# The receptance product of the next sequence, moved behind two groups of transposes in TensorE's order

## The chip, the cores and the metric

The kernel runs on one core of one Trainium2 chip. Its time is that of the device in microseconds (us). Five engines matter: TensorE (PE, with its weight loads shown as PEld), VectorE (DVE), ScalarE (ACT), GpSimd (POOL) and SyncE (SP, which only issues transfers). Each engine works through its own list of instructions in order and waits on semaphores that the others raise.

## The reference

Inputs are 8 sequences of 512 tokens with 256 channels. After a normalisation, two branches are added to the input: an RWKV layer and a mixture of 16 experts (each expert takes its 256 best tokens by router logit). Only the RWKV layer is touched here:

```
x  = ln1(xn)
xm = x*time_mix + shifted(x)*(1-time_mix) + ...        # attention mix, "xm1"
k, v, r = exp(min(xm@Wk.T, 60)), xm@Wv.T, xm@Wr.T      # key, value, receptance
x  = x + (sigmoid(r) * wkv(k, v)) @ Wo.T               # wkv: a scan over the 512 tokens
x  = ln2(x)                                            # "x3" by channels, "z2" before gain and bias
xm = mix(x)                                            # "xm2"
x  = x + sigmoid(xm@Fr.T) * (relu(xm@Fk.T)**2 @ Fv.T)  # "x4" is the second summand
```

## The kernel before

A first stage normalises all eight sequences and computes the router's logits. The middle stage goes through the RWKV layer sequence by sequence, 128 channels to a partition block (CC = 2 blocks), and runs the search for the experts' thresholds beside it. The last stage runs the sixteen experts.

The middle stage is a software pipeline of seven passes b = 1 to 7, written out by hand: each engine has a function `one(b, k)` with its share of pass b, and semaphores join them. In pass b TensorE does the feed-forward products of sequence b-1 (`ffn(b-1)`), the attention output of sequence b, the last feed-forward products of b-1, and the key, receptance and value products of sequence b+1. Passes 1 to 6 have such a next sequence (`more`); pass 7 has none.

Products in float32 are made from a high and a low part. `project` (L781) does one 256 by 256 projection of 512 tokens: 8 matmuls on the high part (L788, L789), then a wait for the low part and 4 more (L793). `key` writes the PSUM pair K_, `receptance` R_, `value` O_.

What each engine does behind the key product, in its own order, in passes 1 to 6:

- TensorE: `key(b+1)`, `receptance(b+1)`, `x4_tokens(b-1)` (16 transposes, L884 and L885, into O_; waits for x4_ready), `z2_channels(b)` (8 transposes, L892, into V_; waits for z2_ready), `total` (L779, sums the search's counts; waits for clamp_ready and cnt_ready), `value(b+1)` (waits for out_ready), then in the next pass `ffn(b)`: its first projection Fr into R_ waits for th_ready, xm2_ready (high part, block by block) and xm2_lo (low part), then come eight slices f with a `total` behind f = 1, 2, 4 and 6.
- ScalarE: `norm2(b)` writes z2 (L616, four instructions), takes the exponential of the key (L594), waits for the z2 transposes and writes x3 and its mixed form (L624, L625, L627); then `receptance(b+1)` waits for the receptance product and takes its tanh (L599); then `xm2_high(b)` rounds the two blocks of xm2 (L584, twice).
- VectorE: moments of sequence b (`norm2`, with `ffn_end(b-1)` in it, L1236, which raises x4_ready), the key's clamp (L1157), a count of the search (L1131), `ffn_out(b-1)` (L1241, reads O_ behind the x4 transposes and raises out_ready), `mix2(b)` (L1266 behind the z2 transposes, then L1150, L1152, L1153 write xm2), a decision of the search (`decide`, L1139, behind `total`), the scan of the keys (L1160, twice), and, once the value product is there, `wkv(b+1)` with further counts and decisions.
- GpSimd: `xm2_low(b)` subtracts the rounded from the full xm2 (L445, twice) and raises xm2_lo.

ScalarE's part of a pass, as far as the order matters:

```python
                ffn(b - 1, between)
                if more:
                    xm1_high(b + 1)
                norm2(b, b + 1 if more else None)
                if more:
                    receptance(b + 1)
                xm2_high(b)
```

Of the kernel before, what the change touches and what calls it, by code (L numbers as in the profile page):

```python
# [52 lines left out]
def build(nc, x, params, w_proj, w_fk, w_fv, router_w, router_b, fc1, fc1_b, fc2, fc2_b, const, bits_i, bits_f, out):  # L53
# [5 lines left out]
    with ctx:  # L59
# [235 lines left out]
        def after(eng, signal, value):  # L295

            if not (isinstance(value, int) and value <= 0):
                eng.wait_ge(signal, value)
# [31 lines left out]
        def last_of(i, n):  # L330
            return isinstance(i, int) and i == n - 1
# [424 lines left out]
        def _(pe):  # L756
# [21 lines left out]
            def total(o):  # L778
                return M.matmul(o, cst[:, BLOCK:BLOCK + P], cnt[:, 0:1], start=True, stop=True)  # L779

            def project(w, x_h, x_l, pair, ready, lo_ready, count, sig, per_chunk=True):  # L781

                for m in range(CC):
                    o = slice(m * P, (m + 1) * P)
                    for c in range(CC):
                        if m == 0:
                            pe.wait_ge(ready, count - (CC - 1 - c if per_chunk else 0))
                        M.matmul(pair[:, m, :], wproj_h[:, w, c, o], x_h[:, c, :], start=(c == 0), stop=False)  # L788
                        M.matmul(pair[:, m, :], wproj_l[:, w, c, o], x_h[:, c, :], start=False, stop=False)  # L789
                pe.wait_ge(lo_ready, count)  # L790
                for m in range(CC):
                    for c in range(CC):
                        last = M.matmul(pair[:, m, :], wproj_h[:, w, c, m * P:(m + 1) * P], x_l[:, c, :], start=False, stop=(c == CC - 1))  # L793
                last.then_inc(sig, 1)

            def key(b):
                after(pe, relu_done, HF * (b - 1))
                project(0, xm1_h, xm1_l, K_, xm1_ready, xm1_lo, CC * (b + 1), k_done)

            def receptance(b):  # L800
                after(pe, thf_ready, b - 1)
                project(2, xm1_h, xm1_l, R_, xm1_ready, xm1_lo, CC * (b + 1), r_done)

            def value(b):
                after(pe, out_ready, b - 1)
                project(1, xm1_h, xm1_l, O_, xm1_ready, xm1_lo, CC * (b + 1), v_done)

            def hidden_out(b, f):
                pe.wait_ge(hh_ready, b * HF + f + 1)
                for m in range(CC):  # L810
                    last = M.matmul(O_[:, m, :], wfv[:, f, m * P:(m + 1) * P], hr[f % 4][:, :], start=(f == 0), stop=(f == HF - 1))  # L811
                last.then_inc(h_used, 1)
# [43 lines left out]
            def attention_out(b, k):  # L856

                def tokens_of(j):
                    return slice(j * P, (j + 1) * P), V_[:, j // 2, (j % 2) * C:(j % 2 + 1) * C]

                for j in range(TT):
                    t, o = tokens_of(j)
                    for c in range(CC):
                        M.matmul(o[:, c * P:(c + 1) * P], x1p[k][:, c, 1 + j * P:1 + (j + 1) * P], ident,
                                 start=(j % 2 == 0 and c == 0), stop=False, is_transpose=True)
                pe.wait_ge(y_ready, b + 1)
                for j in range(TT):
                    t, o = tokens_of(j)
                    for c in range(CC):
                        M.matmul(o, y_h[:, c, t], wproj_h[:, 3, c, :], start=False, stop=False)  # L870
                        M.matmul(o, y_h[:, c, t], wproj_l[:, 3, c, :], start=False, stop=False)
                pe.wait_ge(y_lo, b + 1)
                for j in range(TT):
                    t, o = tokens_of(j)
                    for c in range(CC):
                        last = M.matmul(o, y_l[:, c, t], wproj_h[:, 3, c, :], start=False, stop=(j % 2 == 1 and c == CC - 1))  # L876
                last.then_inc(x2tok, 1)

            def x4_tokens(b, pair):
                pe.wait_ge(x4_ready, b + 1)  # L880
                for j in range(TT):
                    for c in range(CC):
                        o = pair[:, j // 2, (j % 2) * C + c * P:(j % 2) * C + (c + 1) * P]
                        M.matmul(o, x4T[:, c, j * P:(j + 1) * P], ident, start=True, stop=False, is_transpose=True)  # L884
                        last = M.matmul(o, x3p[:, c, 1 + j * P:1 + (j + 1) * P], ident, start=False, stop=True, is_transpose=True)  # L885
                last.then_inc(x4tok, 1)

            def z2_channels(b):
                pe.wait_ge(z2_ready, b + 1)
                for c in range(CC):  # L890
                    for j in range(TT):
                        last = M.transpose(V_[:, c, j * P:(j + 1) * P], z2[:, j, c * P:(c + 1) * P], ident)  # L892
                last.then_inc(z2T_done, 1)
# [11 lines left out]
            def tail_tokens():  # L905

                pe.wait_ge(relu_done, HF * (NSEQ - 1))
                for q in range(TT):
                    last = M.transpose(K_[:, 1, q * P:(q + 1) * P], xsel[:, q * P:(q + 1) * P], ident)
                last.then_inc(tok_psum, 1)  # L910
                pe.wait_ge(tail_cnt, 3)
                for q in range(TT):
                    last = M.transpose(K_[:, 0, q * P:(q + 1) * P], pos[:, q * P:(q + 1) * P], ident)
                last.then_inc(tail_psum, 1)
# [40 lines left out]
            def one(b, k):  # L955
                more = not last_of(b, NSEQ)
                ffn(b - 1, True)
                pe.wait_ge(total_read, 2 * b)
                attention_out(b, k)
                hidden_out(b - 1, HF - 2)  # L960
                hidden_out(b - 1, HF - 1)
                if more:
                    key(b + 1)
                    receptance(b + 1)
                else:
                    tail_tokens()
                x4_tokens(b - 1, O_)
                z2_channels(b)
                if more:
                    pe.wait_ge(clamp_ready, b + 2)  # L970
                    pe.wait_ge(cnt_ready, b * STEPS + 1)
                    total(K_[:, 1, 0:1]).then_inc(total_done, 1)
                if more:
                    value(b + 1)

            passes(pe, ch, one)
            ffn(NSEQ - 1, False)

# [503 lines left out]
```

## Time and profile before

| what | value |
|---|---|
| median of three runs | 669.47 us (669.04 to 671.51) |
| the profiled execution | 670.96 us, span 669.2 us from its first to its last instruction |
| from the z2 transposes of one pass to those of the next | 46.88 us, passes 1 to 6 |
| busy share of the span | PE 88%, PEld 69%, DVE 79%, ACT 53%, POOL 32% |
| granted TensorE clock | 0.978 in the mean, 1.00 in the passes |

Busy shares are means over unlike stages. A matmul's record overlaps the next one's, so a busy PE isn't PE at its peak; what a stage waits for is read from its idle times and their releasers.

### The profile page before, as it was taken

The numbers are of one execution on the slowest core, as the hardware profiler recorded it, in microseconds if no ns is written. First come the engines' busy times: TensorE is split into PE (matmuls) and PEld (weight loads), VectorE is DVE, ScalarE is ACT, GpSimd is POOL, SyncE is SP. The second block draws the span as 40 slices with busy tenths as digits, with TensorE's granted clock in tenths as the row PEclk, the third lists the DMA queues.
The fourth block names the chain that finished last, engine by engine and source line by source line (L and its number), as shares of the span: only waits on it lengthen the run. The fifth ranks groups of instructions, "written<-read, shape, count | busy, mean of one in ns | idle before, by whom it ended". The sixth has DMA issues, their size and how long they took to land.

```text
span 669.2 us, 9942 instructions
## 1 busy us (share of the span) xinstructions
PE 590.2 (88%) x3311; PEld 463.4 (69%) x3311; DVE 528.1 (79%) x839; ACT 352.1 (53%) x572; POOL 211.7 (32%) x159
## 2 busy tenths in 40 slices
PE   0577889989999899899899996996999999999991
PEld 0342566756656666757667654665999999999991
DVE  4888289699698697796896998937788888888870
ACT  2388355355444453453553523426667777677750
POOL 1434221222113203203212212004266665666542
PEclk9989999999999999999999998999999999999997
DMA  6644300010000100100100101037486777878722
GB/s 218 223 152 132 95 31 0 1 64 1 32 31 0 63 0 0 63 0 0 63 0 0 63 1 63 1 110 270 175 266 190 257 226 203 280 198 252 225 24 31
DMA packets 36469, 66.99 MB, mean 100 GB/s; under 512 B 7744, under 2 KB 30560, under 8 KB 31840
## 3 DMA queue, kind: packets, MB, share of 16 engines
q1 hardware_dynamic: 29904, 56.76, 24.7%
q0 software_dynamic: 6144, 8.65, 7.2%
q10 hardware_dynamic: 400, 1.31, 0.7%
q8 instruction: 11, 0.18, 0.1%
q14 instruction: 10, 0.08, 0.0%
HBM read 52.54 MB, written 13.12 MB: 98 GB/s over the span
## 4 chain that ended last, share of the span: by engine, by line
PE 66%; DVE 16%; issue 6%; ACT 6%; DMA 2%; POOL 2%; SPq 1%; DVEq 0%; ACTq 0%; POOLq 0%
PE pair L811 12%; PE pair L260 12%; PE pair L262 11%; PE pair L261 11%; DVE arena L1160 4%; PE pair L793 2%; PE pair L788 2%; PE pair L789 2%; DVE arena L1176 1%; DMA zT<-in_x 1%; PE pair L775 1%; DVE arena L1170 1%; PE pair L876 1%; PE pair L870 1%; ACT arena L544 1%
## 5 line engine op out<-in xcount | busy, mean ns | idle before, releaser
L260 PE MATMUL pair<-rounded 128*128 128x256 f32 (+1 forms) x640 | 207.3, 324 | 0.0
L262 PE MATMUL pair<-rounded 128*128 128x256 f32 (+1 forms) x640 | 195.7, 306 | 0.0
L261 PE MATMUL pair<-rounded 128*128 128x256 f32 (+1 forms) x640 | 195.4, 305 | 0.0
L445 POOL TENSOR_TENSOR rounded<-arena,rounded 128x512 fp32r<-128x512 f32 (+1 forms) x44 | 71.9, 1647 | 274.2 <-DVE rounded L1205 157.4
L261 PEld LDWEIGHTS pair<-rounded 128*128 128x128 f32 x640 | 123.3, 193 | 8.1 <-issue 4.5
L260 PEld LDWEIGHTS pair<-rounded 128*128 128x128 f32 x640 | 123.3, 193 | 8.0 <-issue 4.5
L262 PEld LDWEIGHTS pair<-rounded 128*128 128x128 f32 x640 | 122.8, 192 | 5.5
L811 PE MATMUL pair<-h,rounded 128*128 128x512 f32 x256 | 119.0, 592 | 0.0
L608 ACT ACTIVATE h<-pair 128x512 f32<-128x512 f32 x64 | 38.2, 598 | 82.7 <-PE pair L262 81.9
L713 ACT ACTIVATE arena<-pair,arena 128x256 f32<-128x256 f32 x128 | 53.7, 471 | 49.4 <-PE pair L262 49.4
L811 PEld LDWEIGHTS pair<-h,rounded 128*128 128x128 f32 x256 | 47.7, 189 | 38.5 <-issue 34.6
L788 PE MATMUL pair<-rounded 128*128 128x512 f32 x128 | 57.9, 452 | 17.1 <-ACT rounded L584 13.7
L509 POOL DMA_INDIRECT y<-arena,idx_s x32 | 66.5, 2080 | 17.7 <-POOL idx_s L505 12.8
L789 PE MATMUL pair<-rounded 128*128 128x512 f32 x128 | 52.7, 412 | 0.0
L1195 DVE RECIPROCAL arena<-arena 128x1024 f32<-128x1024 f32 x8 | 52.4, 6548 | 0.1
L1160 DVE TENSOR_TENSOR_SCAN arena<-decay,arena 128x512 f32<-128x512 f32 x32 | 48.1, 1543 | 0.3
L788 PEld LDWEIGHTS pair<-rounded 128*128 128x128 f32 x128 | 25.2, 197 | 32.4 <-ACT rounded L584 17.8
L1384 DVE CAST rounded<-arena 128x512 fp32r<-128x512 f32 x64 | 28.5, 446 | 23.4 <-ACT arena L713 23.0
L1385 DVE TENSOR_TENSOR rounded<-arena,rounded 128x512 fp32r<-128x512 f32 x64 | 44.3, 693 | 2.2
L497 POOL DMA_INDIRECT arena<-token_rows,idx_g x32 | 39.4, 1232 | 17.8 <-POOL idx_g L493 12.9
L793 PE MATMUL pair<-rounded 128*128 128x512 f32 x128 | 36.8, 411 | 9.2 <-POOL rounded L445 9.2
L1389 DVE SCALAR_TENSOR_TENSOR rounded<-zT,prm,rounded 128x1024 fp32r<-128x1024 f32 x32 | 40.9, 1280 | 3.9 <-ACT rounded L694 3.4
(184 smaller groups left out, 958.1 us busy)
## 6 DMA issues: line engine op xcount, KB each, us to landing
zT<-in_fc SPq DMA_DIRECT2D x32, 1024.0 KB, 7.6
zT<-in_x SPq DMA_DIRECT2D x16, 256.0 KB, 4.4
token_rows<-arena SPq DMA_DIRECT2D x8, 512.0 KB, 3.0
arena<-in_x SPq DMA_DIRECT2D x8, 512.0 KB, 3.5
y<-arena SPq DMA_DIRECT2D x8, 512.0 KB, 2.9
arena<-in_fc_b SPq DMA_DIRECT2D x16, 128.0 KB, 4.1
arena<-in_w_proj SPq DMA_DIRECT2D x1, 1280.0 KB, 7.8
arena<-in_w_fk SPq DMA_DIRECT2D x1, 1024.0 KB, 6.6
```

Of the source, the lines that this page charges most:

```text
L260: nc.tensor.matmul(o, wh, xh, start=start, stop=False)
L261: nc.tensor.matmul(o, wh, xl, start=False, stop=False)
L262: return nc.tensor.matmul(o, wl, xh, start=False, stop=stop)
L445: G.tensor_tensor(lo, v, hi.bitcast(F32), ALU.subtract).then_inc(done, 1)
L509: G.indirect_dma_start(out=out, out_offset=bass.IndirectOffsetOnAxis(ap=idx_s[:, k, h:h + 1], axis=0), in_=yg[k][:, h, :], in_offset=None, ...
L713: last = A.activation(he[fp % 2][:, i, :], V_[:, fp % 2, i * CAP:(i + 1) * CAP], ACT.Gelu, bias=b1f[:, bass.ds(e * FF + 2 * fp + i, 1)])
L788: M.matmul(pair[:, m, :], wproj_h[:, w, c, o], x_h[:, c, :], start=(c == 0), stop=False)
L789: M.matmul(pair[:, m, :], wproj_l[:, w, c, o], x_h[:, c, :], start=False, stop=False)
L793: last = M.matmul(pair[:, m, :], wproj_h[:, w, c, m * P:(m + 1) * P], x_l[:, c, :], start=False, stop=(c == CC - 1))
L811: last = M.matmul(O_[:, m, :], wfv[:, f, m * P:(m + 1) * P], hr[f % 4][:, :], start=(f == 0), stop=(f == HF - 1))
L1160: ch.step(V.tensor_tensor_scan(state[:, c, 1:T + 1], decay[:, c:c + 1].to_broadcast([P, T]), v[:, c, :], 0.0, ALU.mult, ALU.add))
L1195: ch.step(V.reciprocal(den, den))
```

## The change

In `one` of TensorE the call `receptance(b + 1)` goes from its place behind `key(b + 1)` to a place behind `z2_channels(b)` and in front of the wait for the clamp and the search's sum. Nothing else is edited; the other engines' orders and all semaphores stay. Passes 1 to 6 are concerned.

```diff
@@ -961,12 +961,12 @@
                 hidden_out(b - 1, HF - 1)
                 if more:
                     key(b + 1)
-                    receptance(b + 1)
                 else:
                     tail_tokens()
                 x4_tokens(b - 1, O_)
                 z2_channels(b)
                 if more:
+                    receptance(b + 1)
                     pe.wait_ge(clamp_ready, b + 2)
                     pe.wait_ge(cnt_ready, b * STEPS + 1)
                     total(K_[:, 1, 0:1]).then_inc(total_done, 1)
```

## Rows read from the trace of the kernel before

**Rows 1.** The page: busy time, share of the span and instructions of TensorE

```profile
PE 590.2 (88%) x3311; PEld 463.4 (69%) x3311; DVE 528.1 (79%) x839; ACT 352.1 (53%) x572; POOL 211.7 (32%) x159
```

**Rows 2.** Busy times in stretches; columns: stretch, length, PE, PEld, DVE, ACT, POOL, clock, DMA

```profile
168.00:215.00 47.00, 44.62 (x196) 31.34 (x195) 39.05 (x56) 22.12 (x34) 9.47 (x7) 1.00 0.07 23
```

**Rows 3.** Waits from 121 to 356 us (five passes): TensorE's; in total, times, longest

```profile
PE pair L793 <- POOL rounded L445: 5.1, 5, 1.1
PE pair L779 <- DVE junk L1131: 3.4, 5, 0.7
PE pair L788 <- DVE arena L1241: 2.1, 5, 0.4
PE pair L788 <- ACT rounded L584: 0.5, 3, 0.2
```

**Rows 4.** The chain that ended last, over the span: pieces by start, length

```profile
131.52 0.89 PE pair L892 x8
...
219.90 0.92 PE pair L793 x4
222.63 0.91 PE pair L793 x4
225.28 0.89 PE pair L892 x8
...
365.90 0.89 PE pair L892 x8
```

**Rows 5.** TensorE's instructions in time, pass 3: those that waited

```profile
226.69 0.50 PE L788 MATMUL pair<-rounded 128*128 128x512 f32 x1 [0.42 <-DVE arena L1241]
...
229.88 0.50 PE L788 MATMUL pair<-rounded 128*128 128x512 f32 x1 [0.15 <-ACT rounded L584]
...
233.37 1.20 PE L793 MATMUL pair<-rounded 128*128 128x512 f32 x4 [1.06 <-POOL rounded L445]
...
241.32 0.38 PE L779 MATMUL pair<-cnt,cst 128*128 128x1 f32 x2 [0.70 <-DVE junk L1131]
```

**Rows 6.** ScalarE's instructions in time, pass 3, from z2 to the rounding of xm2

```profile
219.42 1.93 ACT L616 ACTIVATE arena<-pair,sm 128x256 f32<-128x256 f32 x4 [5.26 <-DVE sm L1255]
...
226.28 0.78 ACT L624 ACTIVATE arena<-pair,prm 128x512 f32<-128x512 f32 x1 [3.11 <-PE pair L892]
...
227.62 0.78 ACT L627 ACTIVATE arena<-pair,prm 128x512 f32<-128x512 f32 x1
228.28 1.02 ACT L599 ACTIVATE arena<-pair 128x1024 f32<-128x1024 f32 x1
229.19 0.64 ACT L584 ACTIVATE rounded<-arena 128x512 fp32r<-128x512 f32 x1
```

**Rows 7.** VectorE's instructions in time, pass 3

```profile
218.09 1.22 DVE L1236 SCALAR_TENSOR_TENSOR arena<-arena,pair 128x1024 f32<-128x1024 f32 x1 [0.99 <-PE pair L811]
...
222.66 0.08 DVE L1131 DVE_READ_ACCUMULATOR junk<-xs,cand 128x1 f32 x1
225.42 1.22 DVE L1241 TENSOR_TENSOR arena<-pair,arena 128x1024 f32<-128x1024 f32 x1 [2.68 <-PE pair L885]
...
227.76 0.75 DVE L1150 SCALAR_TENSOR_TENSOR arena<-arena,shift 128x512 f32<-128x512 f32 x1 [0.27 <-ACT arena L625]
...
230.60 3.80 DVE L1160 TENSOR_TENSOR_SCAN arena<-decay,arena 128x512 f32<-128x512 f32 x2
```

**Rows 8.** GpSimd's low part of xm2, pass 3

```profile
229.90 3.42 POOL L445 TENSOR_TENSOR rounded<-arena,rounded 128x512 fp32r<-128x512 f32 x2 [11.72 <-ACT rounded L584]
```

**Rows 9.** VectorE and GpSimd starting together on xm1: pass 3, then pass 5

```profile
211.60 1.89 DVE L1153 SCALAR_TENSOR_TENSOR arena<-arena,prm 128x512 f32<-128x512 f32 x1
...
211.65 1.30 POOL L445 TENSOR_TENSOR rounded<-arena,rounded 128x512 fp32r<-128x512 f32 x1 [1.29 <-ACT rounded L584]
...
305.33 0.75 DVE L1153 SCALAR_TENSOR_TENSOR arena<-arena,prm 128x512 f32<-128x512 f32 x1
...
305.38 1.86 POOL L445 TENSOR_TENSOR rounded<-arena,rounded 128x512 fp32r<-128x512 f32 x1 [1.29 <-ACT rounded L584]
```

## The prediction, made before the change was run

> **What bounds the kernel now.** I read the page first: TensorE is the busiest engine of the span [rows 1]. The stretch of one pass says the same of the stage that is changed: TensorE is at work for 44.62 of 47 us at the full granted clock, VectorE for 39.05 [rows 2]. So there are only some 2.4 us of visible idle time in a pass, and the waits say where [rows 3]: TensorE waits for GpSimd's low part of xm2, for a count of the search, for the output sum on VectorE, and hardly for ScalarE. In pass 3 these are 1.06, 0.70, 0.42 and 0.15 us [rows 5], 2.33 us together. The chain of waits then gives the period and the order: the z2 transposes start at 131.52 us in pass 1 and at 365.90 in pass 6, so five periods take 234.38 us, 46.88 each [rows 4]. The six passes look alike, so I work out pass 3 and multiply by six.
>
> What matters in it: behind the z2 transposes comes a chain over three engines (x3 on ScalarE, xm2 on VectorE, its rounding on ScalarE, its low part on GpSimd), and TensorE has only the value product and the first eight matmuls of Fr to put beside it. It runs dry in that place. In front of the z2 transposes it never waits.
>
> **The change part by part.** It adds and removes no instruction; it moves twelve matmuls past 24 transposes. From the ends in the chain, the receptance product takes 223.54 - 220.81 = 2.73 us (222.63 + 0.91 less 219.90 + 0.92, rounded), the x4 transposes 225.28 - 223.54 = 1.74, the z2 transposes 0.89, to 226.17 [rows 4]. In the new order, with nothing late: x4 from 220.81 to 222.55, z2 to 223.44, receptance to 226.17. TensorE is at the same point at 226.17 either way; z2 is 2.73 us earlier, the receptance product 2.63 later.
>
> Does TensorE now wait ahead of the transposes, where the receptance product was the cover? x4 needs ffn_end, done at 218.09 + 1.22 = 219.31 [rows 7], 1.50 us before 220.81. z2 needs ScalarE's normalisation, done at 219.42 + 1.93 = 221.35 [rows 6], 1.20 us before 222.55. Both have time left, so this costs nothing; past these 1.20 us each us of lateness costs a us of pass.
>
> VectorE. The output sum started at 225.42, 0.14 behind the x4 transposes, after 2.68 us of idle [rows 7]. Now it may start at 222.69, but the count is in front of it until 222.66 + 0.08 = 222.74; it ends at about 224.0, so TensorE's 0.42 us wait for it ahead of the value product goes. The first instruction of xm2 started 1.48 us behind x3 (227.76 against 226.28 [rows 6, 7]); x3 started 0.11 behind the z2 transposes and now starts at 223.55, so L1150 at 225.03 and the scans, 2.84 behind it [rows 7], at 227.87. That is 2.73 us earlier, on VectorE's side.
>
> ScalarE is where part of it is lost. In its order the tanh of the receptance stands between x3 and the rounding of xm2. Before, the receptance product was long done, and the tanh followed x3 at once at 228.28. Now the three x3 instructions, 2.00 us to the start of the tanh [rows 6], are through at 225.55, and the tanh waits for the product's end at 226.17. It can't start before that. The hand-over from matmuls to ScalarE and the first matmul behind the transposes aren't shown in this order; I bound both together by 0 below and by 0.11 plus as much again above (0.11 is the hand-over from the z2 transposes), and take 0.08, between them: tanh at 226.25, 2.03 us earlier than before (1.89 to 2.11). The first rounding follows 0.91 behind it, at 227.16 [rows 6], GpSimd's low part 0.71 behind that, at 227.87 [rows 6, 8].
>
> Now two things start at the same moment, 227.87: GpSimd's subtraction and VectorE's scan. Before, GpSimd was 0.70 us ahead, and the two engines then alternated: both low parts were done 3.42 us after GpSimd's start [rows 8], both scans 230.60 + 3.80 - 229.90 = 4.50 us after it [rows 7, 8]. Who goes first in a near tie is seen at xm1: with VectorE 0.04 to 0.05 us ahead, it was VectorE that was held up in five of six passes (1.89 us instead of 0.75) and GpSimd in one (1.86 instead of 1.30) [rows 9]. So at equal starts I take GpSimd as first, and then both ends move with its start, by 2.03 us.
>
> The Trainium skill (SBUF — State Buffer, SBUF: two separate sides) states that GpSimd and a VectorE operation with two inputs in SBUF take a shared pair of ports as an exclusive lock, and that whichever starts first has it for the whole instruction. The exclusion agrees with these rows; by the start times of the records alone the rule would give VectorE the pair in all six xm1 cases, and in the new tie at least as often as not, which is the rival "scan first" below.
>
> TensorE. Value starts at about 226.27 and takes a projection's 2.73 us, to 229.00; the rounding has moved by 2.03 and value by 0.42, so the 0.15 us wait goes. Fr's first eight matmuls, 2.73 - 0.92 = 1.81 us, end at 230.8 to 231.0. The low part is there at 231.29, L793 starts at 231.34 instead of 233.37 [rows 5, 8]. A wait of 0.3 to 0.5 us is left. VectorE's chain behind the scans (value times key, scans, counts) is 2.03 earlier too, and so is the count for which TensorE waited at 241.32; that wait of 0.70 stays. Behind it TensorE sets the pace again, so nothing more moves. In idle times the gain looks smaller than 2.03: a matmul's record of 0.39 or more outlasts the 0.23 us to the next one (2.73 over 12), so each visible wait is about 0.16 too short.
>
> Sum: 6 x 2.03 = 12.2 us. Behind pass 6 everything starts from this chain, so it is carried through pass 7 and the experts. The profiled execution took 670.96 us (span 669.2, 1.8 around it), so that would become 658.8; it was 1.5 us above the median of 669.47, within the spread of the three runs. I forecast on the median: 657.3 us.
>
> **The rivals.**
>
> Forecast (tanh sets the pace, GpSimd first): 2.03 a pass, 657.3. Its own range is 656.8 to 658.1 (2.11 to 1.89 a pass).
>
> Scan first: if VectorE takes the tie, the first low part runs only behind the first scan, the second behind the second. With the pieces of the alternation, about (4.50 - 1.30)/3 = 1.1 us each [rows 7 to 9], the scans end at about 231.3 and the low parts at 232.4; L793 starts 0.9 earlier than before, the count is 3 us earlier, so the 0.70 us wait goes as well: 1.6 a pass, 9.7 in all, 659.8. It speaks for it that the calculated starts are equal and one of six ties went this way, against it that five did not.
>
> More than that: if every visible wait vanished (2.33 a pass, 14.0), 655.5. The tanh's place in ScalarE's order speaks against it.
>
> No change: VectorE's count holds TensorE at the same time as before, so what is won at L793 is waited away at L779. The 0.70 us wait speaks for it; against it, that the search and the scans stand behind L1241 and xm2 in VectorE's order, and those sat idle for the transposes that are moved (2.68). 669.5.
>
> Slower: the cover at the z2 transposes is too thin. If z2 were ready D us later than 221.35, TensorE would stand for D - 1.20, and the receptance product, tanh and low part with it. At D = 1.20 + 2.03 = 3.23 nothing is won; at D = 4 each pass is 0.77 longer, 4.6 in all, 674.1. The 0.99 us that VectorE waits inside these moments [rows 7] speak for a thin cover; that the whole chain up to z2 hangs on TensorE's own earlier matmuls, which don't move against it, speaks against.
>
> **How the numbers follow.** Forecast 0.70, scan first 0.15 (also where only some passes do so), more 0.05, no change 0.05, slower 0.05. Faster by over 0.5% (3.3 us, about what a measurement of this kernel can tell from no change) are the first three, 0.90; same 0.05; slower 0.05. The range takes in the first three cases, with 1 us on each side for the median's own spread: 654.5 to 661.
>
> **What the profile after would show.** Period of the z2 transposes near 44.85 us; no wait of TensorE for L1236, L616 or L1241; ScalarE's idle time now in front of the tanh L599, about 0.6 us, with the receptance product as releaser; L793 still waiting for L445 by 0.3 to 0.5 us, L779 for L1131 by 0.7; scans ending 4.5 us behind GpSimd's start. I am wrong if TensorE idles ahead of L884 or L892, if the low parts take over 4 us, or if the time before the tanh isn't there.

## The result, and the profile after

The changed kernel took 659.57 us (median of four runs, 657.98 to 661.12) against 669.90 us for the kernel before on the same chip: a ratio of 0.984 with a 95% interval of 0.981 to 0.987. Timed again over five rounds it took 658.28 against 670.79 us, 0.981 (0.978 to 0.983). The forecast was 657.3, 0.982 of the median it was made on; it lies in both intervals, and 659.57 in the range of 654.5 to 661.

The chain of waits of the changed kernel gives the period, as [rows 4] did before (start, length):

```profile
129.54 0.89 PE pair L892 x8
...
353.75 0.89 PE pair L892 x8
```

Five periods now take 224.21 us, 44.84 each instead of 46.88: 2.04 us a pass. TensorE's instructions of pass 3 in time, beside [rows 5] (in brackets the idle time and what ended it):

```profile
219.05 1.04 PE L892 MATMUL pair<-cst,arena 128*128 128x128 f32 x8
...
221.77 1.07 PE L793 MATMUL pair<-rounded 128*128 128x512 f32 x4
222.67 0.28 PE L779 MATMUL pair<-cnt,cst 128*128 128x1 f32 x2
222.81 0.47 PE L788 MATMUL pair<-rounded 128*128 128x512 f32 x1
...
227.99 1.21 PE L793 MATMUL pair<-rounded 128*128 128x512 f32 x4 [0.35 <-POOL rounded L445]
...
235.94 0.38 PE L779 MATMUL pair<-cnt,cst 128*128 128x1 f32 x2 [0.67 <-DVE junk L1131]
```

The waits for the output sum (0.42) and for the rounding (0.15) are gone, that for the low part has shrunk from 1.06 to 0.35, that for the count has stayed. No wait stands ahead of the transposes. ScalarE of the same pass, beside [rows 6]:

```profile
220.21 0.78 ACT L624 ACTIVATE arena<-pair,prm 128x512 f32<-128x512 f32 x1 [0.39 <-PE pair L892]
...
221.55 0.77 ACT L627 ACTIVATE arena<-pair,prm 128x512 f32<-128x512 f32 x1
222.87 1.03 ACT L599 ACTIVATE arena<-pair 128x1024 f32<-128x1024 f32 x1 [0.55 <-PE pair L793]
223.79 1.14 ACT L584 ACTIVATE rounded<-arena 128x512 fp32r<-128x512 f32 x2
```

The new wait stands in front of the tanh L599: 0.55 us, released by the receptance product. VectorE and GpSimd, beside [rows 7] and [rows 8]:

```profile
219.34 1.22 DVE L1241 TENSOR_TENSOR arena<-pair,arena 128x1024 f32<-128x1024 f32 x1
...
224.53 4.49 DVE L1160 TENSOR_TENSOR_SCAN arena<-decay,arena 128x512 f32<-128x512 f32 x2
```

```profile
224.49 3.44 POOL L445 TENSOR_TENSOR rounded<-arena,rounded 128x512 fp32r<-128x512 f32 x2 [9.66 <-ACT rounded L584]
```

The output sum starts without a wait; scan and low part do meet, 0.04 us apart, GpSimd first.

Of TensorE's two waits in this pass, the one for the count comes later and sets the period. The chain of waits of the pass goes to it over x3, xm2 and the two scans of the keys, which GpSimd's low part holds up: they take 4.49 us, where the next two scans, with GpSimd at rest, take 2.34. In the chain (start, length):

```profile
224.53 1.39 DVE arena L1160
225.92 0.86 issue
226.78 2.23 DVE arena L1160
229.01 1.12 DVE arena L1170
```

The next two scans on VectorE:

```profile
230.83 2.34 DVE L1160 TENSOR_TENSOR_SCAN arena<-decay,arena 128x512 f32<-128x512 f32 x2
```

The chain ends at the second sum at 235.94, behind VectorE's count. So GpSimd's start counts twice: for TensorE's wait at L793 and, through the end of the scans, for the count. The kernel before has the same chain, from its scans (their last piece at 232.18, 2.21 us) to its second sum at 241.32.

The spans, 669.2 and 657.8 us, differ by 11.4, not by 6 x 2.04 = 12.2. The rest was lost ahead of the passes: the z2 transposes of sequence 0, which this change doesn't touch, started at 84.62 us before and at 85.36 after, 0.74 later. The stage in front varies by such amounts from run to run (84.30 in the second profile of the changed kernel, whose span was 656.5 us).

### The profile page after: what moved, and what is told of

The parts are those of the page before. It is cut to its first block, busy times and chain, and to the rows that moved or that the text cites. A ratio compares the mean times of both kernels' runs of the same rounds, so it can differ in the third digit from the quotient of the medians.

```text
span 657.8 us, 9942 instructions
## 1 busy us (share of the span) xinstructions
PE 585.5 (89%) x3311; PEld 464.5 (71%) x3311; DVE 532.0 (81%) x839; ACT 351.8 (53%) x572; POOL 210.9 (32%) x159
## 4 chain that ended last, share of the span: by engine, by line
PE 62%; DVE 18%; issue 6%; ACT 4%; DMA 3%; POOL 2%; SPq 2%; ACTq 0%; DVEq 0%; POOLq 0%
PE pair L811 13%; PE pair L260 12%; PE pair L262 12%; PE pair L261 12%; DVE arena L1160 5%; DVE arena L1176 1%; PE pair L793 1%; SPq L353 1%; PE pair L788 1%; DMA zT<-in_x 1%; DVE arena L1170 1%; ACT arena L544 1%; PE pair L870 1%; PE pair L876 1%; PE pair L871 1%
## 5 line engine op out<-in xcount | busy, mean ns | idle before, releaser
L1160 DVE TENSOR_TENSOR_SCAN arena<-decay,arena 128x512 f32<-128x512 f32 x32 | 52.2, 1670 | 0.3
L793 PE MATMUL pair<-rounded 128*128 128x512 f32 x128 | 37.6, 417 | 5.1 <-POOL rounded L445 5.1
```

The costliest lines, as they stand in the source:

```text
L1160: ch.step(V.tensor_tensor_scan(state[:, c, 1:T + 1], decay[:, c:c + 1].to_broadcast([P, T]), v[:, c, :], 0.0, ALU.mult, ALU.add))
```

## The experiments

Theory: the pass is set by the chain z2 transposes, x3, tanh, rounding, low part, which TensorE meets directly and, through the scans that the low part holds up, at the count; the early transposes shorten it, and the tanh, which now waits for the receptance product, limits the gain. Rivals: the gain comes from the earlier x4 transposes and output sum; or the tanh isn't on the path. The period of the z2 transposes (from pass 1 to pass 6, over 5) tells these apart better than the time of a single run.

**Half of the move.** In the changed kernel:

```diff
                 x4_tokens(b - 1, O_)
-                z2_channels(b)
                 if more:
                     receptance(b + 1)
+                z2_channels(b)
+                if more:
                     pe.wait_ge(clamp_ready, b + 2)
```

> Half of the move: the receptance product stands between the x4 and the z2 transposes. Theory (the chain from the z2 transposes over x3, tanh, rounding and low part sets the pass): z2 ends where it did before the change, so the period stays near 46.9 us; only TensorE's 0.42 us wait ahead of the value product goes, and is waited away at the low part. Rival (the earlier output sum on VectorE is what gained): period near 44.8, or at least 0.42 shorter, 46.5.

The chain of waits of this kernel:

```profile
131.24 0.89 PE pair L892 x8
...
365.83 0.89 PE pair L892 x8
```

The period is 46.92; the one run took 668.16 beside 669.15 us. The wait for the output sum vanished and came back further on: ahead of Fr TensorE now stands 0.8 us a pass for the rounding of xm2, where it stood 0.2 at most. So early x4 transposes alone gain nothing in the period; z2 has to be early as well. Early z2 transposes with late x4 ones were not run.

**Further back.** The receptance product behind the value product:

```diff
                 if more:
-                    receptance(b + 1)
                     pe.wait_ge(clamp_ready, b + 2)
...
                 if more:
                     value(b + 1)
+                    receptance(b + 1)
```

> The receptance product goes further back, behind the value product; the z2 transposes stay as early as in the changed kernel. Theory (the tanh waits for the receptance product and holds the rounding of xm2 behind it): the product ends about 3.3 us later, the tanh starts 3.3 later, the low part about 2.7 to 3.0 later, and TensorE loses 2.2 to 2.4 a pass against the changed kernel: period 47.0 to 47.3, at or above that of the kernel before. Rival (the early z2 is all that counts, the tanh is not on the path): period stays near 44.8.

ScalarE in pass 3 of this kernel:

```profile
225.87 0.78 ACT L627 ACTIVATE arena<-pair,prm 128x512 f32<-128x512 f32 x1
230.72 1.02 ACT L599 ACTIVATE arena<-pair 128x1024 f32<-128x1024 f32 x1 [4.07 <-PE pair L793]
231.64 1.14 ACT L584 ACTIVATE rounded<-arena 128x512 fp32r<-128x512 f32 x2
```

z2 is as early as in the changed kernel, but the tanh waits 4.07 us for the product, and the rounding with it. The transposes start at 128.50 in pass 1 and 365.60 in pass 6: period 47.42, 671.86 us beside 669.15. This was 0.1 more than expected. The tanh's place in ScalarE's order is on the path: where the product goes too far back, all of the gain and more is lost.

**z2 late, in both orders.** The key's exponential ahead of z2 on ScalarE:

```diff
+                if next_keys is not None:
+                    keys(next_keys)
                 act.wait_ge(ln2_ready, b + 1)
...
                 last.then_inc(z2_ready, 1)
-                if next_keys is not None:
-                    keys(next_keys)
```

In the new order:

> The changed kernel, with the key's exponential on ScalarE ahead of the four z2 instructions instead of behind them, so that z2 is ready about 3.7 us later. Theory (in the new order nothing covers the wait for z2 beyond 1.2 us): TensorE stands ahead of the z2 transposes for about 2.5 us, period 47.3 to 47.4, some 0.5 above the kernel before and 3 us slower in all. Rival (there is slack behind, the wait is absorbed): period near 44.8 to 45.5.

In the old order:

> The kernel before, with the same late z2 (the key's exponential ahead of it). Theory: there the receptance product covers it, z2 is ready about 0.2 us ahead of its transposes, period stays at 46.9. Rival (z2 set the pace in the old order too): period 2 us or more longer.

The chain of waits in the old order, with late z2:

```profile
134.55 0.89 PE pair L892 x8
...
368.91 0.89 PE pair L892 x8
```

The period stays at 46.87: the receptance product covers the lateness. (The time, 673.94 beside 669.15 us, is longer all the same; against the profile of the kernel before, 2.9 us of it stand ahead of the passes, where the same function runs for sequence 0.) In the new order TensorE runs dry:

```profile
133.30 1.09 PE L892 MATMUL pair<-cst,arena 128*128 128x128 f32 x8 [2.48 <-ACT arena L618]
...
278.78 1.09 PE L892 MATMUL pair<-cst,arena 128*128 128x128 f32 x8 [2.48 <-ACT arena L618]
326.32 1.09 PE L892 MATMUL pair<-cst,arena 128*128 128x128 f32 x8 [2.48 <-ACT arena L618]
373.85 1.97 PE L892 MATMUL pair<-cst,arena 128*128 128x128 f32 x8 [2.48 <-ACT arena L618]
```

The 2.48 us of idle time are as expected, to 0.02. The period wasn't: 48.1 in the mean, 48.5 in three of five passes and 47.5 in two; the run took 677.23 us. TensorE's clock goes with the difference: over the 3 us behind the wait the granted clock was 0.73, 0.61 and 0.50 in the three long passes and 1.00 in the two short ones. Two of these stretches (stretch, length, busy, granted clock, DMA):

```profile
230.30:233.30 3.00, 3.00 (x11) 0.50 0.50 173
278.78:281.78 3.00, 3.00 (x17) 1.00 0.50 173
```

In pass 3 the engine came out of the idle time at half the clock, 1.2 GHz, in pass 4 at 2.4 GHz.

**The count.** In VectorE's `wkv`, the first decision and the second count ahead of the denominator (in the last pass as before):

```diff
+                if search and not tail:
+                    decide(b, 0)
+                    count()
                 for c in range(CC):
                     ins = ch.step(V.scalar_tensor_tensor(den[:, c, :], ek[:, c, :], first[:, c:c + 1], bp[:, c, 0:T], ALU.mult, ALU.add))
...
-                if search:
+                if tail:
                     decide(b, 0)
-                    if tail:
-                        threshold()
-                    else:
-                        count()
+                    threshold()
```

With it the changed kernel itself was timed again:

> The changed kernel unaltered, timed again for a narrower interval. Theory: six passes shorter by 2.04 us each, 12.2 of 669.9 us, ratio 0.982 plus or minus 0.002; period 44.84. Rival (part of it is given back outside the passes): ratio nearer 0.985 and above, though the period is the same.

Ratio 0.981 (0.978 to 0.983), period 44.84: nothing that the interval shows is given back.

> The changed kernel, with the search's first decision and second count ahead of the two instructions of the denominator on VectorE, in passes 1 to 6. Theory (TensorE still waits 0.67 us at the second sum for that count, and nothing else is behind it): the count comes 1.3 us earlier, that wait goes, period 44.0, 5 us less in all than the changed kernel, about 654.5 us. Rival (VectorE or the low part of xm2 holds TensorE as well, so the wait comes back in another place): period 44.5 to 44.8.

```profile
128.89 1.04 PE L892 MATMUL pair<-cst,arena 128*128 128x128 f32 x8
...
232.74 0.28 PE L779 MATMUL pair<-cnt,cst 128*128 128x1 f32 x2
...
348.36 1.04 PE L892 MATMUL pair<-cst,arena 128*128 128x128 f32 x8
```

The second sum has no wait any more, the period is 43.89, and the time 653.24 us, 0.973 (0.970 to 0.975) of the kernel before: 5.0 us less than the new order alone. The gain of 0.95 us a pass is more than the visible wait of 0.67; part of the difference is the 0.16 us by which the prediction finds each visible wait too short. The low part now ends the pass: TensorE's wait of 0.35 us for it is the only one left. In the old order:

> The kernel before, with the search's first decision and second count ahead of the two instructions of the denominator, in passes 1 to 6. Theory (the wait for the count stands behind the part that the move shortens and is a cost of its own): the same 0.8 to 1.0 us a pass as in the new order, period 45.9 to 46.1, some 5 us in all. Rival (the move and the count are one limit, seen twice): no gain in the old order, period 46.9.

The transposes start at 130.96 and 360.38: period 45.88, 665.41 us beside 671.20. The count costs 0.95 us a pass in the new order and 1.00 in the old; it is a term of its own that the move neither removed nor made (the old order was run once). Read the other way, the move gains 2.04 us a pass where the count ends the pass, and 1.99 (45.88 to 43.89) where the low part does: it shortens both ways by nearly the same.

**Who goes first.** The scans ahead of the fifth decision:

```diff
                 if more:
-                    decide(b, 4)
                     scan_keys(b + 1)
+                    decide(b, 4)
```

> The changed kernel, with the two scans of the keys ahead of the fifth decision on VectorE, so that the first scan starts about 0.6 us ahead of GpSimd's first low part. Theory (scan and low part exclude each other and the earlier start goes first): alternation scan, low part, scan, low part; low parts done about 0.4 us later, scans about 1.7 us earlier, TensorE's wait at the low part longer by 0.4 to 0.9 and the wait for the count shorter; period 44.4 to 44.8. Rival (GpSimd goes first in any case): both ends as in the changed kernel, period 44.84.

VectorE and GpSimd in pass 3:

```profile
222.99 3.38 DVE L1160 TENSOR_TENSOR_SCAN arena<-decay,arena 128x512 f32<-128x512 f32 x2
```

```profile
223.68 3.77 POOL L445 TENSOR_TENSOR rounded<-arena,rounded 128x512 fp32r<-128x512 f32 x2 [9.67 <-ACT rounded L584]
```

With 0.69 us of lead the scan has the first turn; the scans end 3.38 us after their start instead of 4.49, the low parts 3.77 after theirs instead of 3.44. The transposes start at 129.72 and 350.90, period 44.24, 0.6 better than the new order, at the better end of what was expected: the count gains more than the low part loses. TensorE no longer waits for the count, and waits 0.68 us for the low part instead of 0.35.

**The tanh behind the rounding.**

```diff
-                if more:
-                    receptance(b + 1)
                 xm2_high(b)
+                if more:
+                    receptance(b + 1)
```

> The changed kernel, with ScalarE's tanh of the receptance behind the two roundings of xm2. Theory (the tanh costs 0.55 us of waiting in the chain, but the low part then meets VectorE's third instruction of xm2, and the count is the next limit within 0.7 us): gain small, period 44.2 to 44.9. Rival (the tanh alone stands between the 2.04 us won and the 2.73 by which z2 is earlier): period 44.15.

```profile
130.31 0.89 PE pair L892 x8
...
354.75 0.89 PE pair L892 x8
```

Period 44.89, at the upper end of what was expected. VectorE and TensorE in pass 3 say why it doesn't help:

```profile
224.03 1.87 DVE L1153 SCALAR_TENSOR_TENSOR arena<-arena,prm 128x512 f32<-128x512 f32 x1
```

```profile
227.61 0.49 PE L788 MATMUL pair<-rounded 128*128 128x512 f32 x1 [0.90 <-ACT arena L599]
```

The earlier low part now holds up xm2's last instruction (1.87 us instead of 0.75), and the decision and the scans behind that instruction start later. The count ends the pass again: its sum (L779) starts 16.76 us behind the start of the transposes (220.09 to 236.85), where the changed kernel has 16.73 (219.21 to 235.94). Ahead of that Fr waits 0.90 us for the tanh, which has to free its PSUM pair. The tanh's wait of 0.55 us is not a term that can be had alone.

**The last wait.** In the kernel with the early count, TensorE's 0.35 us wait for the low part is filled with the first slice:

```diff
-                project(4, xm2_h, xm2_l, R_, xm2_ready, xm2_lo, CC * (b + 1), fr_done)
+                project(4, xm2_h, xm2_l, R_, xm2_ready, xm2_lo, CC * (b + 1), fr_done,
+                        between=(lambda: slice_high(0)) if search else None)
...
+                if between is not None:
+                    between()
                 pe.wait_ge(lo_ready, count)
```

`slice_high(0)` issues the four high-part matmuls of slice 0; its low part follows behind Fr's. The wait for `clamp_ready`, which frees K_, goes ahead of Fr with them; TensorE shows no idle time there.

> The new order with the early count, and with the four high-part matmuls of the first feed-forward slice between Fr's high and low part, so that TensorE has 0.9 us of work where it waited for xm2's low part. Theory (that wait is the last one of the pass in which TensorE runs dry): period 43.4, about 3 us less in all than with the early count alone, about 650 us. Rival (the later tanh of Fr's product, or VectorE, then holds TensorE): period 43.9.

The z2 transposes of this kernel, and a later sum (lines have moved):

```profile
128.79 1.04 PE L905 MATMUL pair<-cst,arena 128*128 128x128 f32 x8
...
245.08 0.38 PE L779 MATMUL pair<-cnt,cst 128*128 128x1 f32 x2
...
347.81 1.04 PE L905 MATMUL pair<-cst,arena 128*128 128x128 f32 x8
```

Period 43.80, time 653.57 us (0.975, 0.973 to 0.978), no better than 653.24. The theory failed, the rival held: from the transposes to the second sum the pass is 0.47 us shorter (15.59 instead of 16.06), but the sum behind the seventh slice at 245.08 now starts 1.88 us behind the slice's last group of matmuls instead of 1.71 (243.20 to 245.08, where the early count alone has 243.85 to 245.56), and the second sum likewise (1.91 instead of 1.72): the search's counts on VectorE hold TensorE again.

## Why the prediction held, step by step

- **Cover ahead of the transposes** (x4 1.50 us, z2 1.20 us to spare): held; TensorE waits for neither. That there really is nothing behind these 1.20 us is shown by the late z2, which cost 2.48 us of idle time in the new order and nothing in the old.
- **z2 earlier by 2.73, tanh by 2.03.** Held. The receptance product took 2.74 us behind the transposes (220.10 to 222.84), the hand-over to the tanh 0.03, so the 0.08 that was taken for both was 0.04 in all, and tanh and low part came 2.07 us earlier instead of 2.03. The scans then ended 4.53 us behind GpSimd's start instead of 4.50, so the count came 2.04 earlier: two small errors nearly cancelled. ScalarE's wait is 0.55 us where about 0.6 was named.
- **GpSimd first in a near tie.** Held in all six passes, but the even tie that was forecast did not occur: GpSimd's record started 0.03 to 0.11 us ahead of the scan's. In pass 3 the scan started 4.43 us behind the end of the transposes, as forecast, so the 0.04 us of GpSimd's lead are just the 0.04 by which the hand-over was taken too long. By the forecast's own bounds (0 to 0.22 us) GpSimd could have started 0.08 ahead or 0.14 behind; that it came ahead was in part luck. Low parts 3.44 us, scans 4.53 us behind GpSimd's start, as 3.42 and 4.50 before. The Trainium skill (SBUF — State Buffer, SBUF: two separate sides) states that the earlier start takes the shared ports for the whole instruction; with clear leads, 0.70 us before and 0.69 for the early scans, the traces agree in both directions. The near ties don't: beside xm1 in [rows 9] there is the kernel with the tanh last, where VectorE's record of xm2's last instruction starts 0.03 to 0.05 us ahead of GpSimd's (224.03 and 224.06 in pass 3), and VectorE is the one held up, in all six passes (1.87 to 1.88 us).
- **What is left**: 0.35 us at the low part (0.3 to 0.5 forecast), 0.67 at the count (0.70). Period 44.84 (44.85). Held. That the wait for the count stays, and with it the end of the pass, was forecast too, and is what the early count shows in both orders.
- **The sum**: 6 x 2.03 forecast, 6 x 2.04 measured in the passes. The median came out 2.3 us above the forecast, outside the forecast's own range of 656.8 to 658.1; timed again it was 658.28, and the medians differed by 12.5 us instead of 10.3. Of the 2.3 us, 0.74 is the stage ahead of the passes in the profiled execution, the rest is within the runs' spread of 3 us. Which part of that spread stands where in the runs without a profile isn't shown.
- **What was priced wrongly** stands among the rivals. "Each us of lateness costs a us of pass" left out the clock: 2.48 us of idle time cost 2.7 us a pass at the full clock (47.5 against 44.84) and 3.7 where the clock fell (48.5). "If every visible wait vanished (2.33 a pass)" was no upper bound: the forecast itself puts each visible wait 0.16 us too short, and the new order with the early count gained 2.99 a pass on the kernel before (46.88 to 43.89), with 0.35 us of wait still left. And "scan first" was priced as the worse order, 1.6 a pass, with the low parts 1.1 us late; with the scan 0.69 us ahead they were 0.3 late, and the pass gained 2.64 on the kernel before. A true tie that VectorE wins was not run, so the price for that case stays open.

## What to carry to other kernels

A product that covers one wait may be worth more behind the next one: compare how long the work in front of each would have to stand (here 1.20 us of spare time in front of the transposes against 2.33 us of waits behind them), and follow the moved product's own consumer through its engine's order, because it decides how much of the shift arrives (2.04 of 2.73 us). A half move and a move too far are cheap runs: they show whether the first transposed group alone gains anything, and which limit counts. When the first wait goes, look for the next in the same pass before shaving more: the early count gave 5.0 us, the filled low-part wait nothing.

## What the runs showed of the hardware that was not expected

- TensorE's granted clock fell to 0.50 (1.2 GHz) in some passes and not in others, after the same work: 16 transposes, an idle time of 2.48 us, and the z2 transposes. Of six equal idle times, two were followed by 3 us at 1.00, two by 0.50 throughout, and two by 0.61 and 0.73.
- An exclusive turn between VectorE and GpSimd isn't simply a loss: which of the two goes first moved the period by 0.6 us, in favour of the scans.
